# Gate and up matmuls of an FFN, interleaved one by one instead of one after the other

**Trace summary.** How to read it: one execution, slowest core, us unless ns; L and a number is a source line. 1 busy time by engine, 2 the same in 40 slices (tenths; PEclk the granted TensorE clock), 3 DMA queues, 4 the chain that set the end, 5 groups by cost and what they waited for, 6 DMA issues and landing times.

```text
span 1687.4 us, 27976 instructions
## 1 busy us (share of the span) xinstructions
PE 1622.3 (96%) x8436; PEld 1256.1 (74%) x8436; DVE 1277.2 (76%) x1801; ACT 1175.6 (70%) x2876; POOL 1062.7 (63%) x686
## 2 busy tenths in 40 slices
PE   7999999999999999999999999999999999999997
PEld 5777777777677777777677777777677777777676
DVE  7962777777878687777878687777878687777876
ACT  5411798858786778858786777858786777858784
POOL 1900487746686577746686577746686577746685
PEclk9999999999999999999999999999999999999999
DMA  7000332223232222222222222223232222223221
GB/s 270 2 24 1 101 106 89 76 70 95 82 95 77 64 88 88 77 71 93 84 93 76 65 88 88 77 69 95 82 95 76 64 89 88 77 70 95 81 83 64
DMA packets 65601, 137.86 MB, mean 82 GB/s; under 512 B 5312, under 2 KB 5312, under 8 KB 65440
## 3 DMA queue, kind: packets, MB, share of 16 engines
q1 hardware_dynamic: 65440, 135.98, 25.3%
HBM read 133.34 MB, written 2.62 MB: 81 GB/s over the span
## 4 chain that ended last, share of the span: by engine, by line
PE 64%; DVE 15%; ACT 4%; issue 4%; POOL 2%; DVEq 1%; ACTq 0%; POOLq 0%
PE ps L796 37%; DVE acc L1118 6%; PE ps L810 5%; PE ps L860 5%; PE ps L859 5%; PE ps L858 5%; PE ps L825 2%; PE ps L814 2%; DVE cv L1022 2%; POOL ssq L1205 1%; DVE zs L1074 1%; ACT dec L944 1%; DVE ps L1070 1%; ACT cv L929 1%; PE ps L867 1%
## 5 line engine op out<-in xcount | busy, mean ns | idle before, releaser
L1190 POOL TENSOR_TENSOR dec<-dec,cb 128x768 f32<-128x768 f32 x256 | 491.3, 1919 | 265.0 <-ACT dec L954 263.6
L1022 DVE SCALAR_TENSOR_TENSOR cv<-ps,par,cv 128x510 f32<-128x510 f32 (+2 forms) x456 | 340.3, 746 | 152.9 <-ACT cv L929 142.1
L796 PE MATMUL ps<-xn_hi,w_hi 128*128 128x512 f32 x1152 | 343.3, 420 | 1.1 <-PEq L248 1.1
L944 ACT ACTIVATE dec<-c_row,c_g 128x128 f32<-128x128 f32 x1024 | 324.5, 390 | 0.0
L796 PE MATMUL ps<-xn_lo,w_hi 128*128 128x512 f32 x1152 | 317.0, 397 | 0.0
L796 PE MATMUL ps<-xn_hi,w_lo 128*128 128x512 f32 x1152 | 315.9, 396 | 0.0
L1199 POOL TENSOR_TENSOR g_lo<-zs,g_hi 128x512 fp32r<-128x512 f32 x128 | 171.8, 1342 | 183.9 <-ACT g_hi L965 183.9
L796 PEld LDWEIGHTS ps<-xn_hi,w_lo 128*128 128x128 f32 x1152 | 217.3, 189 | 53.3
L796 PEld LDWEIGHTS ps<-xn_lo,w_hi 128*128 128x128 f32 x1152 | 217.6, 189 | 52.6
L796 PEld LDWEIGHTS ps<-xn_hi,w_hi 128*128 128x128 f32 x1152 | 197.9, 190 | 50.5 <-issue 21.5
L1180 POOL TENSOR_TENSOR w_lo<-w_raw,w_hi 128x512 fp32r<-128x512 f32 x143 | 205.3, 1436 | 43.1 <-ACT w_hi L902 43.1
(11 more groups left out here) (142 smaller groups left out, 2415.3 us busy)
## 6 DMA issues: line engine op xcount, KB each, us to landing
c_row<-decays SPq DMA_DIRECT2D x128, 512.0 KB, 3.8
w_raw<-w_in SPq DMA_DIRECT2D x146, 260.0 KB, 2.7
wo_raw<-w_out SPq DMA_DIRECT2D x32, 513.0 KB, 3.6
raw_g<-w_gate SPq DMA_DIRECT2D x4, 688.0 KB, 10.1
raw_u<-w_up SPq DMA_DIRECT2D x4, 688.0 KB, 14.3
raw_d<-w_down SPq DMA_DIRECT2D x3, 768.0 KB, 17.7
acc<-x SPq DMA_DIRECT2D x4, 512.0 KB, 5.3
out<-acc SPq DMA_DIRECT2D x8, 256.0 KB, 2.0
```

Source lines behind the costliest of these rows:

```text
L796: mm = pe.matmul(ps[:, t % 3, :], w[:, tile % 2, k, :], v[:, k, n * HT:(n + 1) * HT], start=(w is w_hi and v is xn_hi and k == 0), stop=(w ...
L944: down = act.activation(dec[:, u % 2, 2 * b + e, 2 * z, :], c_row[:, u % 2, e, c:c + P], ACT.Relu, bias=c_g[:, t, h:h + 1], scale=-1.0)
L1022: tap = dve.scalar_tensor_tensor(out=cur, in0=taps_view(ps[:, t % 3, :], 0, S - d), scalar=par[:, tile, 3 - d:4 - d], in1=cur, op0=ALU.mul ...
L1190: pool.tensor_tensor(v, v, cb[:, 2 * n + b, :, :].rearrange("p c l -> p (c l)") .unsqueeze(1).to_broadcast([P, 2, 3 * P]), ALU.mult).then_ ...
```

**Timings so far.**

- median of 3 runs: 1690.75 us
- the profiled execution's own time: 1689.1 us
- its span in the profile: 1687.4 us
- TensorE matmul, busy: 1622.3 us (96%)
- VectorE, busy: 1277.2 us (76%)
- ScalarE, busy: 1175.6 us (70%)
- GpSimd, busy: 1062.7 us (63%)
- mean granted TensorE clock: 0.995
- gate and up matmuls (L390): 352, starting from 29.2 to 141.2 us
- TensorE idle before L390, released by VectorE's product L617: 8.7 us in 9 waits

**Task.**

```python
def _bitlinear(x, w):
    scale = jnp.mean(jnp.abs(w))
    q = jnp.round(jnp.clip(w / (scale + EPS), -1.0, 1.0))
    return x @ (q * scale).T
# hidden_states: 4 x 256 x 512; w_gate, w_up: 1376 x 512; w_down: 512 x 1376
gate = _bitlinear(hidden_states, w_gate)
up = _bitlinear(hidden_states, w_up)
out = _bitlinear(gate * up, w_down)
...
x = x + mixer(xn) + out
```

**Change tried.** The loops over gate and up are merged: each pair of one gate and one up matmul reads the same xn, and consecutive matmuls add to different banks. Both waits on the ternary weights become one wait for the pair, ahead of the first matmul. Both semaphores are set at the end of the tile. Number, operands and shapes of the matmuls stay the same.

```diff
                 for e in range(EV):
                     n, i, m = e // IT, e % IT, rows(e)
-                    for q, bank, done in ((qg, 2, s_gp), (qu, 4, s_up)):
-                        if e >= 2:
-                            pe.wait_ge(s_prod, e - 1)
-                        if n == 0:
-                            pe.wait_ge(s_q, 2 * e + (1 if q is qg else 2))
-                        for k in range(KC):
-                            for v in (xn_hi, xn_lo):
-                                mm = pe.matmul(ps[0:m, bank + e % 2, :], q[:, k, i * P:i * P + m],
-                                               v[:, k, n * HT:(n + 1) * HT],
-                                               start=(k == 0 and v is xn_hi), stop=(k == KC - 1 and v is xn_lo))
-                        mm.then_inc(done, 1)
+                    if e >= 2:
+                        pe.wait_ge(s_prod, e - 1)
+                    if n == 0:
+                        pe.wait_ge(s_q, 2 * e + 2)
+                    for k in range(KC):
+                        for v in (xn_hi, xn_lo):
+                            first, final = k == 0 and v is xn_hi, k == KC - 1 and v is xn_lo
+                            span = slice(n * HT, (n + 1) * HT)
+                            mg = pe.matmul(ps[0:m, 2 + e % 2, :], qg[:, k, i * P:i * P + m], v[:, k, span],
+                                           start=first, stop=final)
+                            mu = pe.matmul(ps[0:m, 4 + e % 2, :], qu[:, k, i * P:i * P + m], v[:, k, span],
+                                           start=first, stop=final)
+                    mg.then_inc(s_gp, 1)
+                    mu.then_inc(s_up, 1)
```

**Predicted.** VectorE was taken to set the pace from about 44 us, TensorE the loop's second half and the rest. A 2.1 us delay plus up to 0.7 for the copy gave 2.1 to 2.8 us later: 1693.2 us, range 1691.0 to 1694.4.

**Outcome.** Change in run time: +0.22%.

The changed kernel took 1693.53 us, median of 17 runs (1691.75 to 1695.83); the kernel before, in the same rounds, 1690.12 us (17 runs, 1686.55 to 1691.92). The ratio is 1.0022, 95% interval 1.0015 to 1.0030: 3.4 us by the medians, 3.7 by the ratio. The profiled execution of the changed kernel took 1695.14 us, with a span of 1693.4 us and a mean granted clock of 0.992; the one of before had 1689.1, 1687.4 and 0.995.

A forecast was written before the change was run, and what follows sets the result against it.

The forecast's parts named there:

- a late start of TensorE: Opening matmul of tile 0: waits for the up weights, 31.07 instead of 29.18, so 1.9 us of late start.
- ScalarE's copy of the gate sum: End of each gate/up tile: 0.69 us no longer hidden; with the late start, tile 2's product 2.1 us late.
- No gain from alternating banks: Gate and up matmuls: they already start every 0.23 us within a bank and across the step, so no gain expected.
- The rival of the forecast: About 190 matmuls bound by TensorE: alternating banks saves 0.02 us each, 3.6 us, ending at 1689.6; no separate chance given.
- The copy behind tile 11: Twelfth product, at 79.67, which waited for TensorE: the gate's copy adds up to 0.7 us there.
- slower: Whole kernel: the outcome on the slower side of within 0.2%, given 9%.

**Why the prediction was right, and what it missed.**

**The main cause.** The kernel is slower because the merged loop lets the very first matmul wait for the up weights as well as the gate weights. In the kernel before TensorE began with gate at 29.18 us, while VectorE was still making the up weights; now it stood idle for 1.81 us. With that wait alone put into the kernel before, the ratio was 1.0015 (1.0006 to 1.0024). With all of the change but the first of the 22 tiles in its old order it was 1.0004 (0.9995 to 1.0013), no difference clear of the noise. The whole change is 1.0022 (1.0015 to 1.0030), 1693.53 us against 1690.12. Of the 3.8 us by which the mean times of the two kernels differed beside these, about 2.2 are the wait and a copy that it brings into the open, and about 1.6 are more time at half clock; both are estimates from the spans and granted clocks of 10 and 32 runs.

**Why a late start of TensorE reaches the end although TensorE waits later: right.** I said that VectorE, which multiplies gate by up, sets the pace in the first eleven tiles, and that the delay counts only by what it makes VectorE late. The late start, and ScalarE's copy of the gate sum (0.69 us), which no longer hides behind the up matmuls, were to make VectorE's product of tile 2 2.1 us late. Where seven other matmuls filled TensorE's gap, so that the clock stayed full, it came 2.03 us late. With the late start alone, without the copy, 1.4 was expected and 1.45 measured in both profiles. From there on the delay was handed through to the mixer (1.45 at tile 2, 1.4 at the mixer's first matmul in the profile in which the clock stayed full). The mixer only shifts: in the four profiles in which it has five stretches at half clock it took 1526.1 or 1526.2 us, whatever the order of the gate and up matmuls.

**No gain from alternating banks: right.** Matmuls of 512 columns start 0.233 us apart in both orders. The rival of the forecast, 0.02 us less per matmul and 1689.6 us, did not come. The Trainium skill ("TensorE: Matmul & The Clock Gate", section "Back-to-back issue gap") gives two paces at full clock: N / 2.4 + 2.5 ns for the isolated gap of a single matmul, about 216 ns at N = 512 columns, and about 131 ns for 512 columns in a stream in which each matmul has its weight load. No trace of this case shows either; 0.233 us is what these matmuls take, each with its weight load, whichever bank they add to.

**The copy behind tile 11: mis-sized.** I let the open copy add up to 0.7 us at the twelfth product, for the upper end of 2.8. With the gap filled that product did come 0.5 us later than its tile 2 explains (82.11 - 30.23 = 51.88 against 79.67 - 30.32 = 49.35, 2.53 against 2.03), but it was given back at once: VectorE's next operation, the low part of the product, took 0.70 us instead of 1.25. Why it took less is not shown. At VectorE's first addition of the down stage, which follows, the delay was 1.98 (96.62 - 30.23 against 94.73 - 30.32). This term is worth nothing.

**The granted clock: missed.** I took the wait for idle time only. In all three profiles of the changed kernel the clock fell from 2.4 to 1.2 GHz in the gap or up to 1.3 us behind it, and the matmuls of tile 0 started 0.43 us apart instead of 0.23. The product of tile 2 was then 15.03 to 16.56 us behind the first up weights, against 13.76 with full clock: 1.3 to 2.8 us more, on top of the 2.0 of wait and copy. It is the likeliest source of what the medians show beyond 2.0 (3.4): over all its runs beside the others the changed kernel lost about 1.6 us more to half clock than the kernel before. That the gap makes the clock fall is not shown: the times with the gap filled (1.0014, 1.0005 to 1.0023) don't stand clear of those of the changed kernel, and the clock also fell at a later wait, in the down stage, in three of the eight profiles, the one with the gap filled among them. The Trainium skill ("TensorE: Matmul & The Clock Gate", section "HAM oscillation — how this bites in real kernels") tells of a kernel in which the waits for transfers between batches of matmuls send TensorE back to the slow level, so that each batch starts slow. The traces of the changed kernel show the same behind a gap of 1.81 us, shorter than the waits of that example, while two profiles of the old order with the same gap show no fall.

**The size and the chances.** The forecast of 1693.2 us and the range of 1691.0 to 1694.4 held, partly by luck. It left out the clock, about 1.6 us. Against that it took 0.35 us, the middle of 0.0 to 0.7, for a copy that cost nothing, and it started from 1690.75 us, the median of the first three runs, where the 17 runs of the comparison had 1690.12. The rise was forecast as 2.45 us, and 3.4 were measured by the medians. That the time would stay within 0.2% was given 87%; it came to 0.22%, with a lower bound of 0.15%, so "slower" deserved far more than 9%.

**What to carry to other kernels.**

Before merging two loops into one that alternates, ask what each could start with on its own: here TensorE was free to begin with gate 1.9 us before the up weights were there, and the merge made both wait. Keeping the first tile in the old order gives that back and leaves the rest alternating, which in itself neither cost nor gained anything that could be measured. An idle gap of TensorE ahead of a dense stretch should be counted with the chance that the clock falls behind it, here 1.3 to 2.8 us of TensorE's time where it fell, beside 1.8 us of waiting.

**What the runs showed of the hardware.**

- The scatter of this kernel, 1686.55 to 1691.92 us over the 17 runs of before, has steps that the traces name. From the first matmul of the mixer to the end the profiles took 1524.6 and 1524.8 us with four stretches at half clock, 1526.1 to 1526.2 with five, 1527.7 and 1527.9 with six: about 1.6 us for each, and none of the kernels differs from the others there in its code. So two profiles can differ by 3 us in a part that the change does not touch (1524.6 against 1527.9 in the first pair), and the ratio over many runs has to decide.
- The down stage has a wait of 2.1 us for VectorE in every profile. The clock fell at it in three of eight (1.6 or 1.7 us each), so the same wait does not always cost the same.
- PSUM banks: TensorE kept 0.233 us between starts when consecutive matmuls added to different banks and when they added to one.
